# Cross-attention and a routed expert layer: the ring of the routing transposes, the place of the weight splits, and the size of the residual transfers

## The chip, the cores and the metric

The kernel runs on one core of a Trainium2 chip. Its time is the device time in microseconds (us) of one execution; lower is better. The core has TensorE (PE), VectorE (DVE), ScalarE (ACT), GpSimd (POOL), SyncE (SP), which here only issues transfers, and sixteen DMA engines.

## The reference, cut to what matters

```python
x = x + xattn(layernorm(x), ctx_512, ...)         # 16 heads, 4 batches; not touched by the change
z = layernorm(x).reshape(-1, 512)                 # 2048 tokens = 16 tiles of 128
logits = z @ router_w + router_b                  # 8 experts
topk_vals, topk_idx = top_k(logits, 2)
topk_w = softmax(topk_vals)
h = einsum('td,edf->etf', z, expert_w) + expert_b
combined = sum over the two chosen experts of topk_w * silu(h)
y = z + combined @ proj_w + proj_b
out = norm_w * y / sqrt(mean(y * y) + 1e-6)
x = x + out
```

## The kernel before, in words

The attention takes the first 2270 us and is not touched. The function `experts` does the rest, on 16 tiles of 128 tokens, in four stages. Each engine has its own program, written out in order (`@block.tensor`, `@block.scalar` and so on); they meet only through semaphores, and nothing reorders the instructions of one engine. Every fp32 matmul is made of three: each operand is split into a high part (a rounding copy by ACT, `hi`, L1458) and a low part (a subtraction, `low`, L1555 on DVE, L1313 on POOL).

**Routing.** DVE takes the statistics of four tiles at a time (`z_stats`, L1570), ACT normalizes a tile (`z_norm`, L1467), PE transposes it into one of two banks `z_bank` (`turn_z`, L1367), ACT and DVE split the transposed tile (`z_high`, `z_low`) into one of two pairs `zT`, and PE multiplies it with the router's weights (`route`, L1385 and L1387). Between the tiles the eight experts' weights (1 MB each) are split, in the order `SPLIT`: ACT makes every high part (`weights_high`), DVE three low parts, those of `OWN` (`weights_low`, L1555), POOL the other five (L1313). PE waits for all of them ahead of the first expert tile.

**Choice.** DVE picks the two best experts of each token and works out the place of each of the 4096 token-expert pairs in a list sorted by expert. Each expert's pairs take whole tiles of 128, and there are always 39 tiles. `expert_of` says which expert's weights a tile needs.

**Expert tiles.** For each tile t of the 39, POOL gathers 128 rows of z by an indirect DMA (`gather`, L1322), PE transposes them (`turn_rows`, L1367, one tile ahead), ACT and DVE split them, PE makes 12 matmuls of 512 columns (`hidden`), DVE adds the bias (`bias`, L1683), ACT applies silu (`silu`, L1508), and SP stores the tile (`h_scratch`, L1272). The ring for gathered tiles is four deep. Between the tiles POOL makes z + proj_b (`plus`, L1308), and ACT and DVE split `proj_w` (at t = 2 and t = 4).

**Final tiles.** For each of the 16 token tiles, POOL gathers the two expert rows of every token (`fetch`, L1338, ring of five), ACT scales one (`scale_rows`, L1522), DVE adds the other (`combine`, L1701), the sum is transposed and split (`comb_high`, `comb_low`) and multiplied with `proj_w` (`project`). DVE adds `z_plus` (`add_residual`, L1714), ACT squares and sums (`square`, L1532) and takes a root (`y_root`, L1536), DVE scales (`finish`, L1723), and the residual x is added on POOL for two tiles of three (`residual`, L1345) and on DVE for the third (L1727). SP loads the operands `z_plus` and `x_res`, ring of three tiles (`load_residual`, L1256 and L1259), and stores the result (L1287). The load into `x_res` waits for the store of the tile that lay there, and SP issues in order.

## Time and profile before

| | us |
|---|---|
| runs shown: median (lowest to highest of 3) | 2591.81 (2590.31 to 2595.57) |
| the profiled execution, its own time | 2596.24 |
| its span | 2594.3 |
| mean granted TensorE clock | 0.952 |

| engine | busy us (share of the span) |
|---|---|
| PE | 2381.6 (92%) |
| DVE | 1998.8 (77%) |
| ACT | 1626.0 (63%) |
| POOL | 905.4 (35%) |

The profiled execution took 2596.24 us, 1.94 us more than its span and 4.43 us more than the median of the three runs. The shares are averages over the whole program; the changed stages are its last 320 us, so they are read by stretches of the time line below. Times in the rows are counted from the span's start.

### The profile page before, as it was taken

What the parts mean: (1) busy time and instruction counts of PE and PEld (TensorE: products, weight loads), DVE (VectorE), ACT (ScalarE), POOL (GpSimd) and SP (SyncE); (2) the same over time, 40 slices, a digit from 0 to 9 for tenths busy, and PEclk for the clock granted to TensorE, in tenths of its full rate; (3) what the DMA queues carried; (4) which work ended last, traced back from release to release, by engine and by line L of the source; (5) the groups of instructions that cost most, each with busy time, mean ns of one, the idle gap of its engine ahead of it and who ended that gap; (6) DMA issues with size and microseconds to landing.
All of it is one profiled execution on the core that took longest, in us unless ns stands there. A gap on an engine that the chain in (4) does not pass through costs nothing. (4 is left out here: it accounts for less than half of the span.)

```text
span 2594.3 us, 45555 instructions
## 1 busy us (share of the span) xinstructions
PE 2381.6 (92%) x14696; PEld 2133.8 (82%) x14696; DVE 1998.8 (77%) x3989; ACT 1626.0 (63%) x4177; POOL 905.4 (35%) x737
## 2 busy tenths in 40 slices
PE   5999999987999999977999999979999999967976
PEld 3889899975899999966999999858999999865854
DVE  5888888877888888867888888867888888755445
ACT  3766666664777777646777777647677777552333
POOL 1333333312433333302333333313333333232443
PEclk8999999998999999988999999979999999957988
DMA  3222222212222222122222222212222221263766
GB/s 121 67 61 63 63 66 67 59 61 82 57 57 57 57 57 57 39 76 66 57 57 57 57 57 57 79 45 57 58 57 59 58 58 50 111 228 121 240 202 211
DMA packets 116095, 208.28 MB, mean 80 GB/s; under 512 B 15828, under 2 KB 59224, under 8 KB 113816
## 3 DMA queue, kind: packets, MB, share of 16 engines
q1 hardware_dynamic: 109608, 182.53, 23.7%
q0 software_dynamic: 5680, 18.62, 2.5%
q10 hardware_dynamic: 576, 4.19, 0.4%
q8 instruction: 127, 2.08, 0.3%
q14 instruction: 104, 0.85, 0.1%
HBM read 128.15 MB, written 31.20 MB: 61 GB/s over the span
## 5 line engine op out<-in xcount | busy, mean ns | idle before, releaser
L675 ACT ACTIVATE eT_hi<-turn_bank 128x512 fp32r<-128x512 f32 (+1 forms) x1024 | 485.6, 514 | 308.2 <-PE turn_bank L485 304.8
L866 DVE TENSOR_TENSOR eT_lo<-turn_bank,eT_hi 128x512 fp32r<-128x512 f32 (+1 forms) x1024 | 570.2, 583 | 121.7 <-ACT eT_hi L675 119.0
L985 DVE TENSOR_REDUCE mx<-score_bank 128x1 f32<-128x402 f32 (+1 forms) x1024 | 554.4, 567 | 102.1 <-PE score_bank L470 101.3
L747 ACT ACTIVATE e<-score_bank,nmax 128x402 f32<-128x402 f32 (+1 forms) x1024 | 592.0, 595 | 11.6 <-DVE nmax L990 11.6
L485 PE MATMUL turn_bank<-ident,e 128*128 128x128 f32 (+1 forms) x3328 | 465.9, 274 | 14.6 <-DVE eT_lo L866 13.5
L469 PE MATMUL score_bank<-kr,qc_hi 128*128 128x402 f32 (+1 forms) x1024 | 403.1, 394 | 31.9 <-ACT e L747 9.4
L485 PEld LDWEIGHTS turn_bank<-ident,e 128*128 128x128 f32 (+1 forms) x3328 | 389.5, 140 | 46.5 <-issue 11.3
L337 POOL TENSOR_TENSOR wr_lo<-wr_in,wr_hi 128x768 fp32r<-128x768 f32 x64 | 118.1, 1845 | 842.3 <-ACT wr_hi L675 842.3
L470 PE MATMUL score_bank<-kr,qc_lo 128*128 128x402 f32 (+1 forms) x1024 | 356.7, 348 | 0.0
L357 POOL TENSOR_TENSOR straight<-straight,turned_q 128x512 f32<-128x512 f32 x180 | 230.4, 1294 | 216.4 <-DVE turned_q L876 216.4
L337 POOL TENSOR_TENSOR qr_lo<-straight,qr_hi 128x512 fp32r<-128x512 f32 x188 | 241.2, 1298 | 67.4 <-ACT qr_hi L675 65.9
L469 PEld LDWEIGHTS score_bank<-kr,qc_hi 128*128 128x128 f32 x1024 | 196.1, 191 | 70.6 <-ACT e L747 36.3
L506 PEld LDWEIGHTS ctx_bank<-eT_hi,kvl_hi 128*128 128x128 f32 (+1 forms) x1664 | 216.8, 191 | 17.2 <-DVE eT_lo L866 6.7
L506 PE MATMUL ctx_bank<-eT_hi,kvl_hi 128*128 128x256 f32 (+1 forms) x1664 | 222.4, 284 | 8.2 <-DVE eT_lo L866 8.2
L506 PE MATMUL ctx_bank<-eT_lo,kvl_hi 128*128 128x256 f32 (+1 forms) x1664 | 221.0, 283 | 0.0
L506 PEld LDWEIGHTS ctx_bank<-eT_lo,kvl_hi 128*128 128x128 f32 (+1 forms) x1664 | 216.8, 191 | 5.1
L506 PE MATMUL ctx_bank<-eT_hi,kvl_lo 128*128 128x256 f32 (+1 forms) x1664 | 217.7, 281 | 0.0
L506 PEld LDWEIGHTS ctx_bank<-eT_hi,kvl_lo 128*128 128x128 f32 (+1 forms) x1664 | 213.4, 189 | 0.0
L747 ACT ACTIVATION_READ_ACCUMULATOR e<-score_bank,nmax 128x1 f32 x1024 | 211.0, 206 | 0.0
L470 PEld LDWEIGHTS score_bank<-kr,qc_lo 128*128 128x128 f32 x1024 | 197.6, 193 | 8.4 <-issue 3.9
L932 DVE SCALAR_TENSOR_TENSOR x<-turn_bank,recip,x 128x512 f32<-128x512 f32 x256 | 180.4, 744 | 7.4 <-PE turn_bank L401 5.5
L675 ACT ACTIVATE qr_hi<-straight 128x512 fp32r<-128x512 f32 x192 | 121.0, 631 | 63.8 <-POOL straight L357 55.9
(213 smaller groups left out, 4199.6 us busy)
## 6 DMA issues: line engine op xcount, KB each, us to landing
wr_in<-in_w_first SPq DMA_DIRECT2D x64, 384.0 KB, 3.4
kr<-new_keys_hi SPq DMA_DIRECT2D x168, 100.5 KB, 2.2
kr<-new_keys_lo SPq DMA_DIRECT2D x168, 100.5 KB, 2.2
wq_in<-in_w_first SPq DMA_DIRECT2D x64, 256.0 KB, 2.6
wo_in<-wo_scratch SPq DMA_DIRECT2D x48, 256.0 KB, 2.7
h_scratch<-h SPq DMA_DIRECT2D x39, 256.0 KB, 2.8
early_ew<-in_expert_w SPq DMA_DIRECT2D x8, 1024.0 KB, 12.4
kr<-new_keys_hi SPq DMA_DIRECT2D x56, 99.0 KB, 2.2
```

The source lines that it names most:

```text
L337: return nc.gpsimd.tensor_tensor(out, full, f32(high), ALU.subtract)
L357: nc.gpsimd.tensor_tensor(straight[:, m, :], straight[:, m, :], turned_q[:, m, :], ALU.add).then_inc(rope_sum, 1)
L469: nc.tensor.matmul(score_bank[:, c, 0:width], q[0], k, start=True, stop=False)
L470: nc.tensor.matmul(score_bank[:, c, 0:width], q[1], k, start=False, stop=True).then_inc(scores_ready, 1)
L485: mm = nc.tensor.transpose(turn_bank[g % 2][0:rows, i, :], e32[:, lt * P:lt * P + rows], ident[:])
L506: mm = nc.tensor.matmul(out, kvl[kp][0:rows, lt, :], eT[half][ep][0:rows, lt, :], start=(part == 0 and lt == 0), stop=(part == 2 and lt == ...
L675: return nc.scalar.activation(out, in_, ACT.Copy)
L747: nc.scalar.activation(e32[:, lo:lo + width], score_bank[:, c, 0:width], ACT.Exp, bias=nmax[:, at.p, t:t + 1], accum_out=sums[:, at.p, t, ...
L866: return nc.vector.tensor_tensor(out, full, f32(high), ALU.subtract)
L932: nc.vector.scalar_tensor_tensor(x1[:, j, :], out, recip[:, p, j:j + 1], x1[:, j, :], ALU.mult, ALU.add).then_inc(op_done, 1)
L985: nc.vector.tensor_reduce(mx[:, c:c + 1], score_bank[:, c, 0:CHUNKS[c][2]], AX.X, ALU.max).then_inc(max_part, 1)
```

## The change

The four stages are touched as follows.

- **Routing:** the transposes go into the four banks `hid_bank` and the split tiles into four pairs `zTs`, so that PE may transpose three tiles ahead (it was one). ACT splits the weights of experts 0 to 3 here, one of them ahead of the first root, three at the ends of the groups of four; DVE splits none, POOL four.
- **Choice:** one more DVE step makes the number of tiles of each expert at least one, so that tile t never needs an expert above t.
- **Expert tiles:** ACT splits the weights of experts 4 to 7 at t = 0 to 3, DVE the low parts of 4 and 5 at t = 1 and 2, POOL those of 6 and 7 after the gathers of t = 5 and 7. PE waits for an expert's weights at the tile of that number. `proj_w` is split at t = 9 (ACT) and t = 11 (DVE).
- **Final tiles:** `z_plus` and `x_res` are rings of three pairs of tiles. A load and a store move two tiles (512 KB). The first pair is loaded where the three tiles were, the second and third once the last matmul of the expert tiles is done, because they lie in the space of the expert weights. `scale_rows` runs three tiles ahead (it was two), and `combine` stands ahead of `mean_square`.

```diff
-SPLIT = (3, 0, 4, 1, 5, 2, 6, 7)
+AHEAD = 4
-    OWN = (0, 1, 2)
+    OWN = (4, 5)
+    SHARED = (0, 1, 2, 3, 6, 7)
...
+            def load_residual(k):
+                if k >= 3:
+                    sp.wait_ge(s["y_ready"], 2 * k - 4)
+                    sp.wait_ge(s[f"out_stored{k % 3}"], 16 * (k // 3))
+                two = slice(2 * k, 2 * k + 2)
+                sp.dma_start(z_plus[k % 3][:], plus_dram[:, two, :]).then_inc(s[f"res_in{k % 3}"], 16)
+                sp.dma_start(x_res[k % 3][:], x1_dram[:, two, :]).then_inc(s[f"res_in{k % 3}"], 16)
...
-                    for n in range(3):
-                        load_residual(n)
-            for n in range(NT):
-                name, count = added(n)
-                sp.wait_ge(s[name], count)
-                sp.dma_start(out_rows[:, n, :], x_res[n % 3][:]).then_inc(s[f"out_stored{n % 3}"], 16)
-                if n + 3 < NT:
-                    load_residual(n + 3)
+                    load_residual(0)
+            sp.wait_ge(s["hid_ready"], TILES)
+            for k in (1, 2):
+                load_residual(k)
+            for k in range(NT // 2):
+                for n in (2 * k, 2 * k + 1):
+                    name, count = added(n)
+                    sp.wait_ge(s[name], count)
+                sp.dma_start(out_rows[:, 2 * k:2 * k + 2, :], x_res[k % 3][:]).then_inc(s[f"out_stored{k % 3}"], 16)
+                if k + 3 < NT // 2:
+                    load_residual(k + 3)
@@ gpsimd, expert tiles @@
                 gather(t)
+                if t in (5, 7):
+                    weights_low(SHARED[AHEAD + (t - 5) // 2])
@@ tensor, routing @@
             def turn_z(n):
                 pe.wait_ge(s["z_ready"], n + 1)
-                if n >= 2:
-                    pe.wait_ge(s["z_lo"], n - 1)
-                turn(z_bank[n % 2], tile_at(n), s["z_turned"])
+                if n >= 4:
+                    pe.wait_ge(s["z_lo"], n - 3)
+                turn(wide_bank(n), tile_at(n), s["z_turned"])
...
-            turn_z(0)
+            for n in range(3):
+                turn_z(n)
             for n in range(NT):
-                if n + 1 < NT:
-                    turn_z(n + 1)
+                if n + 3 < NT:
+                    turn_z(n + 3)
                 route(n)
@@ tensor, hidden(t) @@
+                if t < E:
+                    if t in OWN:
+                        pe.wait_ge(s["w_lo_dve"], OWN.index(t) + 1)
+                    else:
+                        pe.wait_ge(s["w_lo_pool"], SHARED.index(t) + 1)
...
-            pe.wait_ge(s["w_lo_dve"], len(OWN))
-            pe.wait_ge(s["w_lo_pool"], E - len(OWN))
@@ scalar, expert tiles @@
+                if t < E - AHEAD:
+                    weights_high(AHEAD + t)
-                if t == 2:
+                if t == 9:
@@ scalar, final tiles @@
-            scale_rows(0)
-            scale_rows(1)
+            for n in range(3):
+                scale_rows(n)
             comb_high(0)
@@ vector, choice and expert tiles @@
+            step(nc.vector.tensor_scalar(tiles_of[:], tiles_of[:], 1.0, None, ALU.max))
...
+                if t in (1, 2):
+                    weights_low(OWN[t - 1])
-                if t == 4:
+                if t == 11:
@@ vector, final tiles @@
                 if n + 1 < NT:
                     comb_low(n + 1)
+                if n + 2 < NT:
+                    combine(n + 2)
                 if n >= 1:
                     mean_square(n - 1)
-                if n + 2 < NT:
-                    combine(n + 2)
```

ACT between the first and second group of tiles in the routing, before and after. `z_std` is the root of a group, `zT_hi` the high part of a transposed tile, `ew_hi` that of an expert's weights, `early_x` and `x_late` the tiles that are normalized.

```order
L1458 ACTIVATE zT_hi<-z_bank 128x512 [waits x_z_turned]
L1467 ACTIVATE early_x<-early_x,z_shift,z_rstd 128x512 [waits x_z_bias]
L1458 ACTIVATE ew_hi<-early_ew 128x2048 [waits expert_weights_in3]
L1458 ACTIVATE zT_hi<-z_bank 128x512 [waits x_routed,x_z_turned]
L1467 ACTIVATE early_x<-early_x,z_shift,z_rstd 128x512 [waits x_z_bias]
L1458 ACTIVATE zT_hi<-z_bank 128x512 [waits x_routed,x_z_turned]
L1467 ACTIVATE early_x<-early_x,z_shift,z_rstd 128x512 [waits x_z_bias]
L1463 ACTIVATE z_std<-z_var 128x4 [waits x_z_var]
L1458 ACTIVATE ew_hi<-early_ew 128x2048 [waits expert_weights_in0]
L1458 ACTIVATE zT_hi<-z_bank 128x512 [waits x_routed,x_z_turned]
```

```order
L1475 ACTIVATE zT_hi<-hid_bank 128x512 [waits x_z_turned]
L1484 ACTIVATE early_x<-early_x,z_shift,z_rstd 128x512 [waits x_z_bias]
L1475 ACTIVATE zT_hi<-hid_bank 128x512 [waits x_z_turned]
L1484 ACTIVATE early_x<-early_x,z_shift,z_rstd 128x512 [waits x_z_bias]
L1475 ACTIVATE zT_hi<-hid_bank 128x512 [waits x_z_turned]
L1484 ACTIVATE early_x<-early_x,z_shift,z_rstd 128x512 [waits x_z_bias]
L1475 ACTIVATE ew_hi<-early_ew 128x2048 [waits expert_weights_in1]
L1480 ACTIVATE z_std<-z_var 128x4 [waits x_z_var]
L1475 ACTIVATE zT_hi<-hid_bank 128x512 [waits x_routed,x_z_turned]
```

Of the two splits that stood in and behind a group one is left, and it stands ahead of the root, where ACT waits for the statistics.

POOL from the last splits of the routing to the eighth gather of the expert tiles, before and after.

```order
L1313 TENSOR_TENSOR ew_lo<-early_ew,ew_hi 128x2048 [waits x_w_hi] x4
L1322 DMA zin<-z_scratch,r_token_of 128x512 [waits x_z_turned,x_tokens_ready,x_z_stored1,x_z_stored0]
L1322 DMA zin<-z_scratch,r_token_of 128x512 x3
L1322 DMA zin<-z_scratch,r_token_of 128x512 [waits x_t_turned] x3
L1308 TENSOR_TENSOR z_plus<-z_plus,early_pb 128x512 [waits x_z_back0]
L1322 DMA zin<-z_scratch,r_token_of 128x512 [waits x_t_turned] x2
```

```order
L1325 TENSOR_TENSOR ew_lo<-early_ew,ew_hi 128x2048 [waits x_w_hi] x3
L1333 DMA zin<-z_scratch,r_token_of 128x512 [waits x_z_turned,x_tokens_ready,x_z_stored1,x_z_stored0]
L1333 DMA zin<-z_scratch,r_token_of 128x512 x3
L1333 DMA zin<-z_scratch,r_token_of 128x512 [waits x_t_turned] x2
L1325 TENSOR_TENSOR ew_lo<-early_ew,ew_hi 128x2048 [waits x_w_hi]
L1333 DMA zin<-z_scratch,r_token_of 128x512 [waits x_t_turned]
L1320 TENSOR_TENSOR z_plus<-z_plus,early_pb 128x512 [waits x_z_back0]
L1333 DMA zin<-z_scratch,r_token_of 128x512 [waits x_t_turned]
L1325 TENSOR_TENSOR ew_lo<-early_ew,ew_hi 128x2048 [waits x_w_hi]
```

A split of 2048 columns now stands between the sixth and the seventh gather, and another between the eighth and the ninth.

## Rows read from the trace of the kernel before

**Rows 1.** Busy time by stretch, the whole core, with its column line.

```profile
core 0: us, PE busy (x) PEld busy (x) DVE busy (x) ACT busy (x) POOL busy (x), PEclk, DMA share, GB/s
2276.00:2331.00 55.00, 41.32 (x192) 39.66 (x192) 27.96 (x59) 36.50 (x45) 19.47 (x5) 0.50 0.60 228
2357.00:2494.00 137.00, 130.47 (x624) 105.16 (x624) 56.56 (x83) 50.15 (x80) 57.63 (x55) 0.96 0.66 216
2519.00:2587.00 68.00, 48.09 (x211) 36.07 (x209) 44.63 (x90) 27.12 (x69) 32.83 (x31) 0.94 0.74 236
```

**Rows 2.** PE's time line in the routing: start, duration, what, [idle before <-releaser].

```profile
2282.75 1.11 PE L1367 MATMUL z_bank<-ident,early_x 128*128 128x128 f32 x4
2285.23 1.11 PE L1367 MATMUL z_bank<-ident,early_x 128*128 128x128 f32 x4
...
2295.72 0.38 PE L1385 MATMUL logit_bank<-rw,zT_hi 128*128 128x16 f32 x1 [4.43 <-DVE zT_lo L1555]
...
2321.83 0.38 PE L1385 MATMUL logit_bank<-rw,zT_hi 128*128 128x16 f32 x1 [1.16 <-DVE zT_lo L1555]
...
2330.07 0.35 PE L1387 MATMUL logit_bank<-rw,zT_lo 128*128 128x8 f32 x1
```

**Rows 3.** DVE's and ACT's time lines at the first boundary of two groups.

```profile
2287.62 1.87 DVE L1570 BATCH_NORM_STATS2 z_stats<-x_late 128x6 f32<-128x512 f32 x3
...
2290.84 1.89 ACT L1458 ACTIVATE ew_hi<-early_ew 128x2048 fp32r<-128x2048 f32 x1
...
2292.77 2.29 DVE L1555 TENSOR_TENSOR ew_lo<-early_ew,ew_hi 128x2048 fp32r<-128x2048 f32 x1 [1.43 <-ACT ew_hi L1458]
```

**Rows 4.** DVE's and POOL's time lines at the start of the choice.

```profile
2329.66 4.49 POOL L1313 TENSOR_TENSOR ew_lo<-early_ew,ew_hi 128x2048 fp32r<-128x2048 f32 x1 [1.95 <-ACT ew_hi L1458]
...
2331.51 2.79 DVE L1612 TENSOR_TENSOR level<-logits,r_top 128x128 f32<-128x128 f32 x1
...
2336.11 0.29 DVE L1612 TENSOR_TENSOR level<-rest,r_top 128x128 f32<-128x128 f32 x1
...
2339.69 0.17 DVE L1634 TENSOR_SCALAR r_share<-reach 128x8 f32<-128x8 f32 x1
```

**Rows 5.** Expert tiles: the gathers' landing (source L1322), then time line rows.

```profile
DMA to landing us min/median/max: 3.3/4.4/6.3
...
2368.47 0.94 POOL L1322 DMA_INDIRECT zin<-z_scratch,r_token_of  x1 [4.36 <-PE z_bank L1367]
...
2370.64 0.63 ACT L1508 ACTIVATE h<-h 128x512 f32<-128x512 f32 x1 [0.51 <-DVE h L1683]
...
2380.51 0.60 PE L1367 MATMUL z_bank<-ident,zin 128*128 128x128 f32 x4
```

**Rows 6.** Who waited for whom in the final tiles: total us, times, longest us.

```profile
SPq L1259 <- DMA out_dram<-x_res: 41.9, 13, 4.6
...
DVE y L1714 <- DMA x_res<-x_scratch: 12.1, 7, 2.6
```

**Rows 7.** POOL's and ACT's time lines, first and last of the final tiles.

```profile
2504.98 1.44 POOL L1338 DMA_INDIRECT rows<-h_scratch,r_place_of  x1 [0.30 <-issue]
...
2506.87 0.60 ACT L1458 ACTIVATE zT_hi<-z_bank 128x512 fp32r<-128x512 f32 x1
...
2518.74 1.30 POOL L1345 TENSOR_TENSOR x_res<-y,x_res 128x512 f32<-128x512 f32 x1 [4.52 <-DVE y L1723]
...
2586.96 1.26 POOL L1345 TENSOR_TENSOR x_res<-y,x_res 128x512 f32<-128x512 f32 x1 [4.96 <-DVE y L1723]
```

**Rows 8.** DVE's and PE's time lines within the final tiles.

```profile
2520.66 0.75 DVE L1701 SCALAR_TENSOR_TENSOR rows<-rows,r_w 128x512 f32<-128x512 f32 x1 [0.46 <-ACT rows L1522]
...
2532.97 0.39 PE L1363 MATMUL hid_bank<-pw_hi,zT_lo 128*128 128x512 f32 x1
2536.22 0.66 PE L1367 MATMUL z_bank<-ident,rows 128*128 128x128 f32 x4 [2.87 <-DVE rows L1701]
...
2538.61 0.63 PE L1361 MATMUL hid_bank<-pw_hi,zT_hi 128*128 128x512 f32 x1
```

More of the change, by code:

```diff
@@ L100, in build @@
         expert_inputs = [(place, src, experts_in) for place, src in expert_inputs]
-        for e in SPLIT[:4]:
+        for e in range(AHEAD):
             expert_inputs.append((early["ew"][:, e * KD:(e + 1) * KD, :], expert_w[e], weights_in[e]))
@@ L1165, in experts @@
     zin = [sb(f"zin{i}", [P, D]) for i in range(4)]
-    h = [sb(f"h{i}", [P, D]) for i in range(3)]
-    x_res = [sb("x_res0", [P, D])]
+    h = [sb(f"h{i}", [P, D]) for i in range(4)]
     with ExitStack() as shared:
@@ L1171, in experts @@
         y = [over(shared, f"y{i}", [P, D]) for i in (0, 1)]
+        later = [[over(shared, f"later{k}_{i}", [P, 2, D]) for i in (1, 2)] for k in (0, 1)]
     ew = (sb("ew_hi", [P, E * KD, D], F32R), ew_lo)
@@ L1186, in experts @@
     nw = sb("nw", [P, D])
-    z_plus = [sb(f"z_plus{i}", [P, D]) for i in range(3)]
-    x_res += [sb(f"x_res{i}", [P, D]) for i in (1, 2)]
+    with ExitStack() as shared:
+        zT_more = [tuple(over(shared, f"zT{p}_{half}", [P, KD, P], F32R) for half in ("hi", "lo")) for p in (2, 3)]
+    z_plus = [sb("z_plus", [P, 2, D])] + later[0]
+    x_res = [sb("x_res", [P, 2, D])] + later[1]
+    zTs = zT + zT_more
+    plus_of = lambda n: z_plus[n // 2 % 3][:, n % 2, :]
+    res_of = lambda n: x_res[n // 2 % 3][:, n % 2, :]
     ident, earlier, ones = sb("ident2", [P, P]), sb("earlier", [P, P]), sb("ones", [P, P])
@@ L1238, in _ @@
                 sp.dma_start(four_of(g), x1_dram[:, 4 * g:4 * g + 4, :]).then_inc(s[f"late_in{g}"], 16)
-            for e in SPLIT[4:]:
+            for e in range(AHEAD, E):
                 sp.dma_start(whole_weights(e), expert_w[e]).then_inc(weights_in[e], 16)
@@ L1307, in plus @@
                 pool.wait_ge(s[f"z_back{n % 2}"], 16 * (n // 2 + 1))
[L1308 removed]
+                nc.gpsimd.tensor_tensor(z_plus[0][:, n % 2, :], z_plus[0][:, n % 2, :], pb[:], ALU.add).then_inc(s["plus_ready"], 1)
             def weights_low(e):
[L1311 removed]
+                pool.wait_ge(s["w_hi"], e + 1)
                 hi, lo = split_weights(e)
                 nc.gpsimd.tensor_tensor(lo, whole_weights(e), f32(hi), ALU.subtract).then_inc(s["w_lo_pool"], 1)
[L1315 to L1317 removed]
+            for e in SHARED[:AHEAD]:
+                weights_low(e)
             def gather(t):
@@ L1546, in _ @@
                     square(n - 1)
-                if n + 2 < NT:
-                    scale_rows(n + 2)
+                if n + 3 < NT:
+                    scale_rows(n + 3)
                 if n >= 1:
@@ L1725, in finish @@
                     dve.wait_ge(s["fin_ready"], n + 1)
-                    dve.wait_ge(s[f"res_in{n % 3}"], 32 * (n // 3 + 1))
-                    nc.vector.tensor_tensor(x_res[n % 3][:], y[n % 2][:], x_res[n % 3][:], ALU.add).then_inc(s["dve_out"], 1)
+                    nc.vector.tensor_tensor(res_of(n), y[n % 2][:], res_of(n), ALU.add).then_inc(s["dve_out"], 1)
             dve.wait_ge(s["nw_in"], 16)
```

48 lines of the change are left out of this document (17 added, 31 removed).

## The prediction

> **What bounds the kernel now.** I read first the busy time by stretch. It tells the stages apart: in the routing PE is busy 41 of 55 us at the lower clock (granted 0.50, the 1.2 GHz level), in the expert tiles 130 of 137 us near the upper level (0.96), in the final tiles 48 of 68 us with the DMA engines at 0.74 [rows 1]. So PE bounds the expert tiles: work put among them costs if it holds a tile up. Routing and final tiles have idle time on PE, so there something else ends last. Then the time lines of those two. In the routing, PE takes 2.48 us a tile while it runs (2282.75 to 2285.23) and stands still at the boundaries of the groups of four: 4.43 us before 2295.72, the same again before 2310.41, 1.16 us before 2321.83 [rows 2]. What it waits for is a row of others: statistics of four tiles on DVE, then a high split of weights on ACT, a low split on DVE, and only then the next tile's low part [rows 3]. In the final tiles the table of waits names the ring: SP stood 41.9 us, 13 times, before a load of `x_res`, for the store of the tile that lay there, and the next load and the next store are queued behind; DVE waited 12.1 us in 7 waits for the residual [rows 6]. From the first to the last addition on POOL it is 68.2 us for 15 steps, 4.55 us a tile [rows 7].
>
> **The sum, part by part.** Durations come from the profiled execution, 2596.24 us; that is 4.43 us above the median of 2591.81, so I take the sum off both.
>
> *Routing ring and fewer splits: -12.8 us.* With three tiles transposed ahead, PE leaves the first route with four tiles turned. At the first boundary ACT and DVE have then done the fourth tile's parts by about 2284.6, as the fourth transpose no longer stands behind the second route. The statistics take about 3 us to `z_var`, root and scale 0.7, the two parts 1.3: low part ready near 2289.1. PE has routes 1 to 3 and turns 4 to 7 to do until 2290.9, so it does not wait; the margin is 1.8 us, at the later boundaries more. From 2282.75 [rows 2] there are 12 turns with their routes at 2.48 and three routes alone at about 1.7 (between 2.48 less the turn's 1.11 and 2.48): 34.9 us, end at 2317.6 instead of 2330.4. The split of expert 0 ahead of the first root lies where ACT waits for statistics. Bounds: nothing gained beyond the three waits, -10; -14 if the lone routes are at their short end.
>
> *Choice: -2.3 us.* The first `level` on DVE takes 2.79 us, the second, of the same shape, 0.29 [rows 4]. The long one ends at 2334.30, and POOL's last weight split ran from 2329.66 to 2334.15 [rows 4]. DVE was held until POOL was through. Now POOL's last split of this stage ends long before. That gives 2.5 us back; the step added costs 0.2, as its like on 8 elements (0.17 and the step's wait) [rows 4]. The Trainium skill, "SBUF — State Buffer", section "SBUF: two separate sides", has such a mechanism: an exclusive lock on a shared port, taken for a whole instruction by a GpSimd operation or by a VectorE one with two SBUF inputs. By that rule the trace agrees here, and the reordered `combine` of the final tiles (two SBUF inputs, now sooner behind `finish`) could meet POOL's addition, up to 1.3 us each time; the sum does without that.
>
> *Expert tiles: +7.3 us.* Moved here are four high splits of 1.9 us on ACT, two low ones of 2.3 on DVE and two of 4.5 on POOL [rows 3, 4]. I count from the first gather (2356.76 before). ACT: the first silu ends at 14.5 [rows 5], split of expert 5 to 16.4, high part of tile 3 and silu 1 (which waits for DVE) to 18.8, split of expert 6 to 20.7. The tile's high part queued behind each is late by about as much: tile 4 costs PE 1 us. POOL's split of expert 6 waits for ACT's: 20.7 to 25.2. Behind it in POOL's queue stands the gather of tile 6, now issued at 11.7 (2368.47) [rows 5] and then at 25.3. It lands 3.3 to 6.3 us later, typically 4.4, near 29.4. PE wants it at 23.8 (2380.51) [rows 5], with the 1 us 24.8: 4.5 us of idle. Then `plus`, the gather of tile 7, the split of expert 7 (4.5 us), the gather of tile 8 at about 33.6, landed 38; PE wants it at about 35.8: 2 us more. Later gathers catch up, since POOL needs some 2 us a tile. Sum 7.5; I take 7.3. A wait has a second price: after 2.87 us without work a matmul starts at 0.39 us and stretches to 0.63 [rows 8], a drop to the lower level. If that befalls the tile behind the 4.5 us of idle it costs some 2.5 us, but then it covers the 2 us that PE waits next. `proj_w` at t = 9 and 11 costs what it costs now. Bounds: +3 if the gather lands at its fastest and ACT's delays are absorbed; +14 if every displaced split holds a tile up for its length.
>
> *Final tiles: -8.2 us.* Three terms.
> - The pace. Without the ring DVE's order takes 3.2 us a tile and 0.8 more on each third, where it adds the residual: 3.5. POOL's two gathers (1.25 each with the gap between) and two additions in three give about 3.45 and PE some 3.2. The 0.46 us in which `combine` waited for the scaled rows [rows 8] goes by the two moves. The pair's chain is: store 512 KB (6 to 7 us under load), then two loads (6 to 8), and the ring gives it about 13.5 us at 3.6 a tile, so it is about tight. DMA: at 0.74 busy for 236 GB/s [rows 1] the engines would give about 320; a tile moves 1.31 MB, 4.1 us at the full rate. But six tiles' rows and residuals are in before the first addition, so 15 steps need about 48 us of it. I take 3.75 a tile: 15 x 0.8 = 12.0 us gained. Bounds: 3.5 (-15.8) and 4.55 (nothing).
> - The start. `scale_rows(2)` now stands ahead of the first `comb_high` on ACT. Its second gather is issued at 2504.98 and lands some 3.6 us later, near 2508.6, then 0.7 of scaling; the high part ran at 2506.87 [rows 7] and then runs at 2509.3. The first tile and all behind it are 2.1 to 2.4 us later.
> - The loads of pairs 1 and 2 (2 MB) are issued at the end of the expert tiles, where the DMA engines had little to do, but they run into the first gathers: +1 (0 to 3). The last store is 512 KB instead of 256: +0.7.
>
> Sum of this part: -12.0 + 2.1 + 1 + 0.7 = -8.2 (from -13 to +4).
>
> All: -12.8 - 2.3 + 7.3 - 8.2 = **-16.0 us**. 2596.24 becomes 2580.2; the median becomes **2576** (2575.8).
>
> **The rivals.**
> - *The pairs do not free the final tiles.* The wait of SP is replaced by a longer one, as store and loads are twice as large, and the pace stays at 4.55. For: DMA 0.74 busy, full-rate time of 4.1 a tile near the pace. Against: two of three tiles ran at 3.6 us where the residual was there. Then -15.1 + 7.3 + 3.8 = -4, time 2588.
> - *Every displaced split costs its length.* The expert tiles bound by PE, +14: -9, time 2583.
> - *The routing runs at the upper clock.* With no gaps the granted clock could rise and ACT (1.2 us a tile and the splits) would bound: some 8.5 us less, 2567. Against: PE ran without a gap from 2281.0 to 2291.3 at 0.50 [rows 2], and the mean over the stage is 0.50 [rows 1].
> - *The other side: gathers that come late keep PE at the lower clock in the expert tiles.* Each tile at that level costs 2.5 to 2.7 us more (12 matmuls, 0.24 us more by the record) [rows 8]. PE would wait for a gather, run slowly, and wait again. From six such tiles on the gain is gone; with twelve it is +31, time about 2607. Against: POOL needs 2 us a tile against 3.2, so it gets ahead again after the eighth tile.
> - *The change does not do what it says.* The at-least-one step would add tiles only if an expert had none; 39 are always run, so nothing is added. The ring might give nothing if DVE's statistics alone held PE; the margin of 1.8 us says no. Then -3 for the routing instead of -12.8: 2586.
>
> **How the numbers follow.** Forecast 0.55 (own range 2570 to 2582), full cost of the splits 0.16, pairs free nothing 0.12, upper clock 0.07, ring gives nothing 0.05, late gathers 0.05. A difference of 0.2%, about 5.2 us, is what a measurement of this kernel can tell from no change. Faster by more: the forecast, the splits, the clock, half of the pairs and the ring: 0.86. Within it: the rest of those, 0.09. Slower: 0.05. The range of 8 in 10 takes in the clock's case at one end and that of the pairs at the other: 2566 to 2589.
>
> **What would show it.** Routing: no idle row of over 1 us on PE between the first and the last route, last route some 36.5 us after the first, granted clock 0.50. Choice: the first `level` at 0.29 us. Expert tiles: PE idle some 4 to 5 us before the transposes of tile 6 and some 2 before those of tile 8, on the gathers. Final tiles: first to last addition on POOL 56 us instead of 68.2, `comb_high` of the first tile some 2.4 us later behind its first gather, SP's waits shorter. The forecast is wrong if the pace stays over 4.3 us a tile, if PE shows a low clock over more than two expert tiles, or if PE still waits at the routing's boundaries.

## The result, and the profile after

| kernel | median us (lowest to highest, runs) | ratio to before, 95% interval |
|---|---|---|
| before | 2591.42 (2586.18 to 2595.57, 16) | |
| after | 2584.91 (2579.31 to 2588.59, 16) | 0.9975 (0.9967 to 0.9984) |

The change gains 6.5 us, where 16.0 were forecast. The sign came out as forecast and the time lies within the range (2566 to 2589), but well off the 2576.

The profiled executions differ by more than the medians: the spans are 2594.3 and 2583.0 us. Cut at the same instructions of both, that splits up as follows. Routing is counted from ACT's high part of `rw` to DVE's first step on the logits, the choice to the first gather, the expert tiles to the start of the last bias addition (`h`), and the final tiles from there.

| stage | before | after | difference | forecast |
|---|---|---|---|---|
| attention (not touched) | 2272.2 | 2268.2 | -4.0 | 0 |
| routing | 58.3 | 51.8 | -6.5 | -12.8 |
| choice | 26.2 | 23.9 | -2.3 | -2.3 |
| expert tiles | 135.9 | 142.4 | +6.5 | +7.3 |
| final tiles: to POOL's first addition of `x_res` | 26.0 | 25.8 | -0.3 | +3.1 |
| final tiles: 15 steps, first to last addition | 68.2 | 63.5 | -4.7 | -12.0 |
| final tiles: last addition to the end | 7.3 | 7.4 | +0.1 | +0.7 |
| the five stages behind the attention | 322.1 | 314.8 | -7.3 | -16.0 |

The 4 us of the attention come with code that did not change. In 14 profiled runs of this study it took 2265.9 to 2272.5 us, and before's profile lies at the upper end, with the two others that keep the old place of the splits (experiments 8 and 11). The medians do not show such a difference: take the five stages and the 2 us between a time and its span off them, and 2267 us are left for the attention of before, 2268 for that of after. The five stages, 7.3 us shorter, fit the medians (6.5). So stages are compared below, not spans. Each row is one profile against one; how far a stage spreads with the same code stands ahead of the experiments.

The page of after, part 1:

```profile
PE 2371.5 (92%) x14696; PEld 2125.6 (82%) x14696; DVE 2004.9 (78%) x3989; ACT 1625.4 (63%) x4177; POOL 912.2 (35%) x738
```

The busy time of after by stretch (routing, expert tiles, final tiles; the columns are those of [rows 1]):

```profile
2271.50:2321.00 49.50, 37.87 (x192) 36.74 (x192) 32.17 (x62) 27.07 (x41) 16.91 (x4) 0.53 0.73 276
2340.50:2484.00 143.50, 131.84 (x626) 106.34 (x627) 62.31 (x90) 55.88 (x82) 68.70 (x57) 0.95 0.61 200
2513.00:2576.00 63.00, 45.18 (x207) 34.42 (x205) 44.32 (x89) 26.61 (x68) 33.51 (x31) 0.96 0.66 225
```

PE does the same work. In the routing it still stands idle for a quarter of the stretch, in the expert tiles for 11.7 us instead of 6.5, and in the final tiles the share of the DMA engines fell from 0.74 to 0.66, which speaks against their rate as what sets the pace there now. In the expert tiles the 6.5 us are 5.1 of idle time and 1.4 of busy time (131.84 less 130.47).

**Routing.** The time lines of after (start, duration, engine and line, what, [idle before <-releaser]), PE, then DVE, then POOL:

```profile
2276.53 3.65 PE L1380 MATMUL hid_bank<-ident,early_x 128*128 128x128 f32 x16 [9.95 <-ACT early_x L1484]
2291.51 0.38 PE L1398 MATMUL logit_bank<-rw,zT_hi 128*128 128x16 f32 x1 [4.25 <-DVE zT_lo L1574]
2302.98 0.38 PE L1398 MATMUL logit_bank<-rw,zT_hi 128*128 128x16 f32 x1 [1.20 <-DVE zT_lo L1574]
...
2271.67 3.23 DVE L1596 TENSOR_SCALAR z_var<-z_mv 128x4 f32<-128x4 f32 x1
2278.37 0.17 DVE L1596 TENSOR_SCALAR z_var<-z_mv 128x4 f32<-128x4 f32 x1
2286.45 3.56 DVE L1596 TENSOR_SCALAR z_var<-z_mv 128x4 f32<-128x4 f32 x1
...
2270.37 4.50 POOL L1325 TENSOR_TENSOR ew_lo<-early_ew,ew_hi 128x2048 fp32r<-128x2048 f32 x1 [1.02 <-ACT ew_hi L1475]
2285.48 4.50 POOL L1325 TENSOR_TENSOR ew_lo<-early_ew,ew_hi 128x2048 fp32r<-128x2048 f32 x1 [10.61 <-ACT ew_hi L1475]
```

PE waits 4.25 us at one boundary of two groups, close to the 4.43 of [rows 2]. The reason is new. A step of DVE on four elements a partition, 0.17 us long, takes 3.23 and twice 3.56 us, and it ends (2274.90, 2290.01) as POOL's split ends (2274.87, 2289.98). It stands ahead of the root, and so of the next four tiles. Before, all four took 0.17 (2275.70 to 2305.22), and POOL's splits did not fall on them. Of the three holds, the first is ahead of the first transposes: PE waits 9.95 us there, and 6.89 before.

**Choice.** DVE's first `level`, and the step that was added:

```profile
2320.94 0.29 DVE L1629 TENSOR_TENSOR level<-logits,r_top 128x128 f32<-128x128 f32 x1
...
2327.47 0.17 DVE L1654 TENSOR_SCALAR r_tiles_of<-r_tiles_of 128x8 f32<-128x8 f32 x1
```

The 2.79 us of [rows 4] are gone, as forecast.

**Expert tiles.** PE, POOL (the splits of experts 6 and 7 with the gathers between and behind), and the last of ACT's four high splits:

```profile
2365.36 0.49 PE L1374 MATMUL hid_bank<-ew_hi,zT_hi 128*128 x1 [0.98 <-DVE zT_lo L1574]
2372.22 0.66 PE L1380 MATMUL z_bank<-ident,zin 128*128 128x128 f32 x4 [3.83 <-DMA zin<-z_scratch,r_token_of]
2373.24 0.79 PE L1374 MATMUL hid_bank<-ew_hi,zT_hi 128*128 x1 [0.36 <-issue]
...
2364.10 4.58 POOL L1325 TENSOR_TENSOR ew_lo<-early_ew,ew_hi 128x2048 fp32r<-128x2048 f32 x1 [12.86 <-ACT ew_hi L1475]
2368.84 0.96 POOL L1333 DMA_INDIRECT zin<-z_scratch,r_token_of  x1 [0.16 <-issue]
...
2372.23 4.58 POOL L1325 TENSOR_TENSOR ew_lo<-early_ew,ew_hi 128x2048 fp32r<-128x2048 f32 x1
2376.97 0.96 POOL L1333 DMA_INDIRECT zin<-z_scratch,r_token_of  x1 [0.16 <-issue]
...
2366.90 1.90 ACT L1475 ACTIVATE ew_hi<-early_ew 128x2048 fp32r<-128x2048 f32 x1
```

The gather of tile 6 stands behind POOL's split and comes 25.0 us after the first gather (2343.89; forecast 25.3). PE waits 3.83 us for it (4.5), then runs a tile at the lower clock (its first matmul takes 0.79 us instead of 0.49), which covers the second late gather. Its 12 matmuls take 4.27 us (2373.24 to 2377.51) instead of the 2.88 of an undisturbed tile. About 1 us goes to ACT's displaced high part.

**Final tiles.** Who waited for whom from the first to the last addition, against [rows 6] (total us, times, longest us):

```profile
DVE y_rrms L1742 <- ACT y_rms L1555: 15.7, 15, 3.8
...
ACT rows L1541 <- DMA rows<-h_scratch,r_place_of: 13.4, 7, 3.6
...
SPq L1265 <- DMA out_dram<-later: 12.1, 3, 5.1
...
SPq L1265 <- DMA out_dram<-x_res: 5.5, 2, 3.0
```

The first of these rows in the trace of before:

```profile
DVE y_rrms L1722 <- ACT y_rms L1536: 0.8, 3, 0.3
```

The time lines: the start (POOL's first gather of `rows` behind DVE's last `h`, ACT's first `comb_high`), then ACT and DVE at one tile, then the two longest of DVE's `combine`:

```profile
2486.33 0.69 DVE L1701 TENSOR_TENSOR h<-hid_bank,eb 128x512 f32<-128x512 f32 x1 [2.11 <-PE hid_bank L1376]
...
2490.63 0.94 POOL L1351 DMA_INDIRECT rows<-h_scratch,r_place_of  x1 [16.57 <-DMA h_scratch<-h]
...
2501.31 1.06 ACT L1475 ACTIVATE zT_hi<-z_bank 128x512 fp32r<-128x512 f32 x2
...
2538.30 0.73 ACT L1541 ACTIVATE rows<-rows,r_w 128x512 f32<-128x512 f32 x1 [2.33 <-DMA rows<-h_scratch,r_place_of]
2538.93 0.19 ACT L1555 ACTIVATE y_rms<-y_ms 128x1 f32<-128x1 f32 x1
...
2539.15 0.17 DVE L1742 RECIPROCAL y_rrms<-y_rms 128x1 f32<-128x1 f32 x1 [2.62 <-ACT y_rms L1555]
...
2516.36 1.58 DVE L1721 SCALAR_TENSOR_TENSOR rows<-rows,r_w 128x512 f32<-128x512 f32 x1
...
2544.40 1.58 DVE L1721 SCALAR_TENSOR_TENSOR rows<-rows,r_w 128x512 f32<-128x512 f32 x1
```

SP's wait for stores fell from 41.9 us in 13 times to 17.6 in 5, and DVE's 12.1 us for the residual are gone. In their place DVE waits 15.7 us for ACT's root (0.8 before). (`later` is the name of the second and third pair of both rings.) ACT has `scale_rows(n+3)` ahead of `y_root(n-1)` in its queue, and `scale_rows(n+3)` waits for rows whose gather POOL issues only after an addition. The wait on a transfer for a tile three steps ahead holds up the tile in work: at 2538.30 ACT has waited 2.33 us for rows, and DVE's next step 2.62 us for the root behind them. The pace is 63.5 / 15 = 4.23 us a tile.

### The profile page after: what moved, and what is told of

Same layout as the page of the kernel before. It is cut to its first block and busy times, and to the rows that moved or that the text cites. A ratio compares the mean times of both kernels' runs of the same rounds, so it can differ in the third digit from the quotient of the medians.

```text
span 2583.0 us, 45539 instructions
## 1 busy us (share of the span) xinstructions
PE 2371.5 (92%) x14696; PEld 2125.6 (82%) x14696; DVE 2004.9 (78%) x3989; ACT 1625.4 (63%) x4177; POOL 912.2 (35%) x738
## 3 DMA queue, kind: packets, MB, share of 16 engines
q1 hardware_dynamic: 107176, 182.53, 23.9%
```

## The experiments

Each experiment gives its median time and its ratio to before, run beside it. The median of before was 2591.91 us beside experiments 1, 3, 4 and 6, and 2590.5 beside the others, against 2591.42 in the table above, so differences of times to after are good to about 1 us. All stages below are of profiled executions, in us, in the order routing / choice / expert tiles / start / 15 steps of the final tiles; the end is 7.4 in each. After has 51.8 / 23.9 / 142.4 / 25.8 / 63.5.

A stage is read from one profile of each kernel, so its spread over kernels with the same code in it has to be known. The expert tiles of after, in seven profiles: 140.4 to 145.8. Those with the splits where they stood before, in three: 135.9 to 137.5. The 15 steps with the order of the change, in seven: 61.8 to 63.8; with the old order and the pairs, in four: 56.7 to 58.7. The routing of after, in six: 51.8 each; with the edit of experiment 1, in three: 45.6, 43.8 and 43.8.

**1. POOL's first splits wait for the statistics.**

```diff
                 pool.wait_ge(s["w_hi"], e + 1)
+                if e < 3:
+                    pool.wait_ge(s["z_bias"], e + 2)
```

> The changed kernel, with POOL's low splits of experts 0, 1 and 2 each made to wait until DVE has written the shift of the second, third and fourth group; the split of expert 3 as it was. Theory A (POOL's split holds DVE's small step z_var): the three z_var steps take 0.17 us instead of 3.23, 3.56 and 3.56, PE's idle of 4.25 and 1.20 us between the groups is gone, first to last routing instruction (rw high part to last route) 45.5 us instead of 51.7, and the time falls by about 6 us. Theory B (the step waits for something of DVE's or ACT's own, POOL's split beside it is chance): z_var stays at over 3 us, time within 1 us of the changed kernel.

2577.52 us, ratio 0.9952 (0.9935 to 0.9969); 45.6 / 23.9 / 140.4 / 26.8 / 63.8. DVE's and POOL's rows at the boundary that cost 4.25 us:

```profile
2282.62 0.17 DVE L1598 TENSOR_SCALAR z_var<-z_mv 128x4 f32<-128x4 f32 x1
...
2283.58 4.53 POOL L1327 TENSOR_TENSOR ew_lo<-early_ew,ew_hi 128x2048 fp32r<-128x2048 f32 x1 [3.51 <-DVE z_shift L1604]
```

Theory A held: PE has no idle row between its first transposes and its last route, and the routing takes 45.6 us, where the forecast gave 45.5 (58.3 - 12.8). This hold is 6.2 of the 6.3 us that the routing fell short. It adds up so: the wait ahead of the first transposes is 3.05 us shorter (9.95 to 6.90), those of 4.25 and 1.20 are gone, and PE is busy 2.3 us longer (40.19 instead of 37.87), as its granted clock over the stage is 0.53 without the idle time and 0.56 with it.

**2. POOL's low splits in four pieces of 128x512**, on the changed kernel.

```diff
-                nc.gpsimd.tensor_tensor(lo, whole_weights(e), f32(hi), ALU.subtract).then_inc(s["w_lo_pool"], 1)
+                for k in range(KD):
+                    piece = nc.gpsimd.tensor_tensor(lo[:, k, :], whole_weights(e)[:, k, :], f32(hi[:, k, :]), ALU.subtract)
+                piece.then_inc(s["w_lo_pool"], 1)
```

> The changed kernel with each low split on POOL issued as four instructions of 128x512 instead of one of 128x2048, nothing else. Theory A (DVE's four-element step is held until the POOL instruction that runs has ended, and gets in between two): z_var takes at most 1.2 us instead of 3.2 to 3.6, PE's waits at the second and third boundary shrink from 4.25 and 1.20 to about 2 and 0, routing 47 to 49 us, time 2581. Theory B (POOL keeps the port as long as it has work, or the hold does not come from POOL's instruction at all): z_var as in the changed kernel, 3.2 to 3.6, routing 51.8, time 2584.5. In both the four pieces together take a little longer than 4.5 us.

2577.49 us, ratio 0.9948 (0.9933 to 0.9964); 47.2 / 23.9 / 145.8 / 27.0 / 63.1. The rows at the boundary, POOL, then DVE:

```profile
2282.54 4.96 POOL L1326 TENSOR_TENSOR ew_lo<-early_ew,ew_hi 128x512 fp32r<-128x512 f32 x4 [8.73 <-ACT ew_hi L1477]
...
2283.52 0.32 DVE L1598 TENSOR_SCALAR z_var<-z_mv 128x4 f32<-128x4 f32 x1
...
2284.32 0.73 DVE L1604 SCALAR_TENSOR_TENSOR z_shift<-z_mv,z_rstd 128x4 f32<-128x4 f32 x1
2284.98 0.68 DVE L1576 TENSOR_TENSOR zT_lo<-hid_bank,zT_hi 128x512 fp32r<-128x512 f32 x1
```

Theory A held. The split as a whole takes longer (4.96), yet `z_var` gets in between the pieces: 1.21, 0.17, 0.32 and 0.32 us. `z_shift`, with two inputs in SBUF, is held too, 0.73 instead of 0.16; `zT_lo`, with one input in PSUM and one in SBUF, is not. The two held steps end at 2283.84 and 2285.05, and a quarter and a half of POOL's 4.96 us are over at 2283.78 and 2285.02. So the hold lasts to the end of POOL's running instruction, and it falls on some forms of DVE's steps only. The Trainium skill, "SBUF — State Buffer", section "SBUF: two separate sides", has this mechanism: GpSimd and certain forms of VectorE's instructions share a pair of ports, and whoever starts first has it for its whole instruction. The trace agrees. Of forms with one input, the Trainium skill, "VectorE: DVE Perf Modes", section "Mode 2×_2P — use both read ports for one tensor", says that those with a constant, or plain copies, with SBUF on both sides, can use both read ports. The trace agrees as far as it goes: `z_var` has that form, and it is held at four elements a partition. The expert stage of 145.8 is not the edit's alone: it came the same, with unchanged code in that stage, in experiment 4.

**3. Both moves in the final tiles undone**: `scale_rows` two ahead (and two ahead of the first `comb_high`), behind the squares, and `combine` behind `mean_square`; the pairs stay.

```diff
-                if n + 3 < NT:
-                    scale_rows(n + 3)
+                if n + 2 < NT:
+                    scale_rows(n + 2)
...
-                if n + 2 < NT:
-                    combine(n + 2)
                 if n >= 1:
                     mean_square(n - 1)
+                if n + 2 < NT:
+                    combine(n + 2)
```

> The changed kernel with the order of the final tiles as before: scale_rows two tiles ahead, combine behind mean_square; the pairs stay. Theory A (scale_rows three ahead stands in ACT's queue in front of the root and waits there for a gather): ACT's wait for gathered rows falls from 25.8 us to under 8, the pace of POOL's additions from 4.23 us a tile to 3.8, time 5 to 7 us lower than the changed kernel. Theory B (the DMA engines bound the final tiles, by bytes): the pace stays at 4.1 to 4.3, with the waits at another place, and the time stays. Theory C (the pairs' loads come late): DVE waits for the residual again, some 10 us in total.

2577.17 us, ratio 0.9952 (0.9935 to 0.9968); 51.8 / 23.9 / 142.4 / 25.4 / 56.7. Theory A held: 56.7 / 15 = 3.78 us a tile. The pairs alone give what the forecast took for the change (3.75), and both moves together cost 6.8 us from this profile to that of after; over all profiles (57.8 on average with the old order, 63.1 with the new) it is 5.2. ACT's wait for gathered rows falls from 13.4 us to 0.6, although `scale_rows(n + 2)` still stands ahead of the root: its rows are there. The busy time between the first and the last addition:

```profile
2506.00:2563.00 57.00, 49.44 (x233) 37.56 (x231) 44.17 (x91) 30.66 (x73) 33.22 (x30) 1.00 0.73 241
```

PE runs at the upper level throughout, and the DMA engines are back at 0.73.

**4. The scaled rows still three ahead, but behind the root.**

```diff
-                if n + 3 < NT:
-                    scale_rows(n + 3)
                 if n >= 1:
                     y_root(n - 1)
+                if n + 3 < NT:
+                    scale_rows(n + 3)
```

> The changed kernel with ACT's scale_rows(n + 3) behind y_root(n - 1) instead of ahead of it, all else the same, also the reordered combine. Theory A: the root no longer waits for a gather, so DVE's waits for the root (17.0 us in total now) fall below 8, and the pace to about 3.9, if a little worse than with two tiles ahead since comb_high still stands behind the late gather. Theory B (DMA bound): pace and time as in the changed kernel.

2581.90 us, ratio 0.9959 (0.9945 to 0.9973); 51.8 / 23.9 / 145.8 / 25.8 / 59.7. The pace falls to 3.98, near the 3.9 of theory A but not to the 3.78 of experiment 3. DVE's waits for the root fall from 15.7 us to 4.0; ACT still waits 10.4 for gathered rows, now ahead of `comb_high`.

**5. `scale_rows` two ahead on ACT, `combine` left ahead of `mean_square` on DVE** (the first half of experiment 3's edit alone).

> The changed kernel with the scaled rows made two tiles ahead again on ACT (only two ahead of the first high part), but with DVE's combine left ahead of the mean square, as the change has it. Undoing both gave a pace of 3.78 us a tile and putting the scale behind the root, three ahead, 3.98. Theory A (ACT's order is the whole cause): pace 3.75 to 3.85 us a tile, time 2577.5. Theory B (DVE's combine ahead of the small mean square is a part: the mean square, root, reciprocal and finish of each tile then start up to 0.7 us later, or the combine meets POOL's addition and is held): pace 4.0 us a tile or more, time about 2581, and some combine rows above 1.3 us.

2581.59 us, ratio 0.9968 (0.9957 to 0.9979); 51.8 / 23.9 / 142.1 / 25.7 / 60.4. Theory B held for the pace (4.03 us a tile). DVE's rows on one tile:

```profile
2521.26 0.75 DVE L1721 SCALAR_TENSOR_TENSOR rows<-rows,r_w 128x512 f32<-128x512 f32 x1 [0.80 <-ACT rows L1541]
2521.93 0.14 DVE L1738 TENSOR_SCALAR y_ms<-y_ss 128x1 f32<-128x1 f32 x1
2522.34 0.16 DVE L1742 RECIPROCAL y_rrms<-y_rms 128x1 f32<-128x1 f32 x1 [0.27 <-ACT y_rms L1555]
```

The wait that stands for them, from the first to the last addition (0.7 us in 3 times in experiment 3):

```profile
ACT y_rms L1555 <- DVE y_ms L1738: 11.2, 15, 0.9
```

No `combine` takes over 0.75 us here, against that theory's last point, so the hold by POOL is not its price. Its place is: `combine` waits 0.80 us for ACT, the mean square of 0.14 us stands behind it, and the root and 0.27 us of DVE's waiting come on top. With the old order the root runs beside `combine`. DVE's waits for the root are 4.0 us in all here and 0.8 in experiment 3. So of the 6.8 us ACT's move is 3.1 (63.5 to 60.4) and DVE's 3.7 (60.4 to 56.7). That both cost something also shows in the times (2584.91, 2581.59, 2577.17); the shares hang on one profile each, and profiles of the same code differ by up to 2 us here.

**6. The late low splits all on DVE** (experts 4 to 7, behind the bias at t = 1, 2, 4, 5), none on POOL among the expert tiles.

```diff
-    OWN = (4, 5)
-    SHARED = (0, 1, 2, 3, 6, 7)
+    OWN = (4, 5, 6, 7)
+    SHARED = (0, 1, 2, 3)
...
-                if t in (5, 7):
-                    weights_low(SHARED[AHEAD + (t - 5) // 2])
...
-                if t in (1, 2):
-                    weights_low(OWN[t - 1])
+                if t in (1, 2, 4, 5):
+                    weights_low(OWN[(1, 2, 4, 5).index(t)])
```

> The changed kernel with the low splits of experts 6 and 7 on DVE (t = 4 and 5) instead of on POOL behind the gathers of t = 5 and 7. Theory A (the gather of tile 6 queued behind POOL's split is what stops PE): the idle before the transposes of tile 6 goes, first gather to last bias 137 to 138 us instead of 142.4, time 4 to 5 us lower than the changed kernel. Theory B (ACT's high splits among the tiles cost it, POOL only hides behind them): the stage stays above 141 us, with PE waiting for the low parts instead.

2584.13 us, ratio 0.9962 (0.9947 to 0.9977); 51.8 / 23.9 / 141.8 / 26.2 / 62.8. Theory B held: the stage hardly moves. Two of PE's waits, two rows of POOL, and DVE's split beside the second:

```profile
2366.01 0.49 PE L1372 MATMUL hid_bank<-ew_hi,zT_hi 128*128 x1 [0.95 <-DVE zT_lo L1572]
2370.79 0.49 PE L1372 MATMUL hid_bank<-ew_hi,zT_hi 128*128 x1 [1.30 <-DVE zT_lo L1572]
...
2362.17 3.36 POOL L1320 TENSOR_TENSOR z_plus<-z_plus,early_pb 128x512 f32<-128x512 f32 x1 [5.62 <-DMA z_plus<-z_scratch]
...
2375.38 2.95 POOL L1333 DMA_INDIRECT zin<-z_scratch,r_token_of  x1 [0.15 <-issue]
...
2375.21 2.28 DVE L1572 TENSOR_TENSOR ew_lo<-early_ew,ew_hi 128x2048 fp32r<-128x2048 f32 x1
```

The wait of 3.83 us for a gather is gone, others come in its place. DVE's split also holds POOL: an addition of 1.27 us takes 3.36, beside a split from 2362.11 to 2364.39, and the issue of a gather of 0.96 us takes 2.95 and ends 0.84 us after the split.

**7. ACT's high splits of experts 4 to 7 at the start of the choice**, on top of experiment 6.

```diff
-                if t < E - AHEAD:
-                    weights_high(AHEAD + t)
...
+            for e in range(AHEAD, E):
+                weights_high(e)
             act.wait_ge(s["gap_ready"], 1)
```

> The changed kernel with ACT's high splits of experts 4 to 7 moved from the first four expert tiles to the start of the choice, where ACT stands idle for 9.7 us ahead of the exponential, and all four late low splits on DVE (after tiles 1, 2, 4 and 5). Against the run that had the low splits on DVE alone (expert stage 141.8 us): theory A (ACT's high splits, which stand ahead of a tile's high part four times, are what is left of the price): expert stage 137 to 139 us, choice 23.9, time about 2581. Theory B (the low splits on DVE, 2.3 us each ahead of a tile's low part, are the price): expert stage 141 to 142 us, time about 2584. In neither should the exponential of the choice be later.

2579.97 us, ratio 0.9966 (0.9955 to 0.9977); 51.8 / 23.9 / 137.3 / 26.9 / 63.7. ACT in the choice:

```profile
2312.08 7.30 ACT L1473 ACTIVATE ew_hi<-early_ew 128x2048 fp32r<-128x2048 f32 x4
2319.40 1.28 ACT L1515 ACT_TABLE_LOAD   x1
2323.14 0.22 ACT L1515 ACTIVATE r_ratio<-r_gap 128x16 f32<-128x16 f32 x1 [2.46 <-DVE r_gap L1642]
```

Theory A held. The high splits lie in ACT's idle time, the exponential still waits for DVE, and 4.5 us of the stage's length are gone (141.8 to 137.3). One profile each would not carry this, since the same code spread over 5.4 us. What carries it is that both profiles with this edit, 137.3 here and 136.4 in experiment 12, lie below all of the others with late splits (140.4 to 145.8). The high splits were not moved without the low ones, so what that alone would give is not shown.

**8. Every weight split where it stood before**, on the changed kernel (`SPLIT`, `OWN` = 0, 1, 2 at DVE's boundaries, the rest on POOL, all high splits in the routing).

> The changed kernel with every weight split where it stood before (three low splits on DVE at the boundaries of the routing, five on POOL, all high splits on ACT in the routing); ring of four, step of the choice, pairs and final order as changed. Theory A (the late splits are no gain: what they take out of the routing and the choice they give back among the expert tiles): expert stage 136 us as before instead of 142.4, choice 26.4, and the routing stays near the 51.8 of the changed kernel (50 to 53), since the ring's lead of three tiles covers a low split of 2.3 us on DVE; sum of the stages some 5 us lower, time about 2580. Theory B (the ring alone does not cover DVE's splits): routing 56 to 58 us, expert stage 136, choice 26.4, time about 2587, so the late splits bring a little. In both, z_var of four elements is held only where a split of POOL falls on it.

2576.73 us, ratio 0.9945 (0.9927 to 0.9964); 50.8 / 23.9 / 136.2 / 26.2 / 61.8. PE's waits in the routing:

```profile
2285.55 0.38 PE L1397 MATMUL logit_bank<-rw,zT_hi 128*128 128x16 f32 x1 [1.00 <-DVE zT_lo L1568]
2294.70 0.38 PE L1397 MATMUL logit_bank<-rw,zT_hi 128*128 128x16 f32 x1 [3.83 <-DVE zT_lo L1568]
2306.31 0.38 PE L1397 MATMUL logit_bank<-rw,zT_hi 128*128 128x16 f32 x1 [1.34 <-DVE zT_lo L1568]
```

Theory A held, with one miss: the choice came to 23.9, not 26.4, since POOL's last split now ended at 2323.61, ahead of DVE's first `level` at 2324.27. Beside before, whose splits it shares, the ring alone takes 7.5 us off the routing and 2.3 off the choice. Moving the splits as the change does took 1.0 us the wrong way in the routing and 6.3 in the expert tiles: a loss of some 7 us, and 8.2 by the medians.

**9. Two banks instead of four**, with the repair of experiment 1 (transposes into `z_bank[n % 2]`, one tile ahead).

> The kernel whose POOL splits of experts 0 to 2 wait until the statistics of the next four tiles are through (routing 45.6 us), now with the ring of the transposes cut back to two banks and one tile ahead. It tells what part of the routing's gain is the ring's. Theory A (the ring carries it, as the forecast argued: statistics of about 3 us, root and parts stand in front of the next tile at each boundary, and only a lead of three tiles covers them): a wait of PE of 2 to 2.5 us at each of two boundaries comes back, routing 50 us, time about 2582. Theory B (the splits that left DVE and ACT were what held PE): routing 45.6 to 47 us, time about 2578.

2583.61 us, ratio 0.9972 (0.9962 to 0.9983); 49.7 / 23.9 / 142.9 / 26.7 / 62.8. Theory A held in size, not in place: 4.1 us of the routing are the ring's even with the splits moved, but PE's waits there are three of 1.57, 0.92 and 0.91 us, not two of 2 to 2.5.

**10. Experiments 1 and 3 together.**

> The changed kernel with both repairs at once: POOL's first splits wait for the statistics, and the scaled rows are made two tiles ahead, behind the squares, as before. Theory A (the two causes are independent, each in its own stage): routing 45.6 us, final pace 3.78 us a tile, stage sum 300 to 302 us, time 2571, which is close to what the forecast gave for the change as it stands if its expert tiles cost what they do. Theory B (a common part, for instance in the profiles' own spread): time above 2574.

2571.52 us, ratio 0.9928 (0.9913 to 0.9942); 43.8 / 23.9 / 142.8 / 25.9 / 58.0. Theory A held: the two causes add up, 13.4 us below after, and below the 2576 that was forecast. The routing's 1.8 us below experiment 1 come with the same code and a mean granted clock of 0.57 instead of 0.53; experiment 12 has the same 43.8 at 0.57. So a part of the 13.4 us may be the clock's; what raised it there is not shown.

**11. Experiments 8 and 3 together.**

> Every weight split where it stood before, with the ring of four, the pairs, and the scaled rows two tiles ahead behind the squares: the change without its late splits and without its new order in the final tiles. Theory A (both parts cost, and do so apart): routing 51 us, choice 23.9, expert stage 136, pace 3.8 us a tile, sum 301 us, time 2571, the same as the kernel that keeps the late splits but repairs the routing. Theory B (the pace of the final tiles hangs on something of the run with late splits): pace above 4.0 and time above 2574.

2572.82 us, ratio 0.9926 (0.9911 to 0.9942); 50.8 / 23.9 / 137.5 / 25.2 / 58.7. Theory A held. With the hold repaired, late splits (10) and early ones (11) come out alike: what they take out of the routing they give back among the expert tiles.

**12. All repairs**: experiments 1, 3, 6 and 7.

> All repairs at once: POOL's first splits behind the statistics, ACT's high splits of experts 4 to 7 at the start of the choice, the late low splits all on DVE, scaled rows two tiles ahead behind the squares. Theory A (each repair keeps its worth, since each lies in its own stage): routing 44 to 46 us, choice 23.9, expert stage 137, pace 3.8 us a tile, sum of the stages 295 to 297 us, time 2566. Theory B (the repair of the routing puts off POOL's splits so far that they reach into the choice or the first gathers): choice or expert stage 2 us or more above the run without it, time 2570.

2565.24 us (2564.63 to 2570.33), ratio 0.9907 (0.9892 to 0.9922); 43.8 / 23.9 / 136.4 / 25.6 / 58.0. Theory A held. This beats both kernels, the changed one by 19.7 us, or 17.6 by the two ratios. Beside experiment 10, what 6 and 7 add is 6.4 us in the expert tiles and 6.3 in the time. Its stretches of routing, expert tiles and final tiles:

```profile
2270.00:2314.00 44.00, 37.50 (x192) 36.77 (x192) 24.55 (x67) 35.34 (x46) 19.09 (x8) 0.57 0.85 330
2338.00:2474.00 136.00, 130.63 (x624) 105.23 (x624) 65.06 (x87) 49.18 (x79) 61.60 (x55) 0.96 0.67 219
2500.00:2558.00 58.00, 45.10 (x211) 33.91 (x209) 44.09 (x90) 27.46 (x69) 32.73 (x31) 0.98 0.75 245
```

The expert tiles take the 136 us of before, with four low splits among them, and the final tiles have the DMA share of before, 0.75, at 3.86 us a tile instead of 4.55.

## Why the prediction was wrong, by its own steps

By its own last sign the forecast was wrong: PE still waited at the routing's boundaries (4.25 and 1.20 us).

**Routing, -12.8 forecast, -6.5 measured: the step "The statistics take about 3 us to `z_var`" failed.** It was read from a trace in which no split of POOL fell on `z_var`. The ring's lead itself was right: without the hold the stage takes 45.6 us (experiment 1). But the change moves each high split of ACT to the end of a group, so POOL's low split, released by it, runs while DVE takes the statistics of the next one (2285.48, with DVE's `z_stats` from 2283.54). The forecast read this very hold in the choice, credited its removal and weighed it for `combine`, and did not ask which other steps of DVE POOL's moved splits would meet. The margin of 1.8 us could not take a hold of 3.4 us.

**Choice, -2.3: as forecast**, by the row that it named.

**Expert tiles, +7.3 forecast, +6.5 measured.** The size and the order of events held: gather of tile 6 at 25.0 us after the first, a wait of 3.83 us, one tile at the lower clock, the second late gather covered. The account of the cost did not: the step "tile 4 costs PE 1 us", all that the forecast gave ACT's high splits, is too small, and the wait on the gather of tile 6, "4.5 us of idle", is not a cost whose removal alone pays. Experiment 6 shows that without POOL's splits the stage is still 141.8, and experiment 7 that 4.5 us of this go with the high splits. The shares are not simply additive: one delay hides another, and the largest wait in the trace was not the one whose removal paid. That the sum came near the measured 6.5 was in part luck. The tile at the lower clock cost 1.4 us and not the 2.5 of the forecast, as its last matmuls were back at 0.39 us.

**Final tiles, -8.2 forecast, -4.9 measured.** Two terms missed, in opposite directions.
- *The pace, -12.0 forecast, -4.7 measured.* The failed step is "The 0.46 us in which `combine` waited for the scaled rows goes by the two moves". For the pairs the reading was right (3.78 to 3.91 us a tile in the four profiles with the old order, 3.75 forecast). The two moves were taken for a small gain; they cost 6.8 us from profile to profile, 5.2 on average. For ACT's move the forecast did not name what is queued behind the new wait: `y_root` of the tile in work. For DVE's, it left out that `mean_square` releases the root, so every tile pays for what stands ahead of it.
- *The start, +2.1 and +1 forecast, -0.3 measured.* ACT's first `comb_high` did come later behind its first gather: 10.7 us instead of 8.1 (2506.87 in [rows 7], the first gather at 2498.73), so the mechanism is there (+2.5). Against it, the last store of `h` landed sooner: from the last bias to the first gather 4.3 us instead of 6.0. The first addition came 10.8 us behind `comb_high` instead of 11.9. Over 14 runs the start lies between 25.2 and 27.0, so a term of 1 us here can't be told from spread: whether the loads of the pairs cost anything stays open.
- The hold of `combine` by POOL's addition, which the sum left out, came in two tiles (1.58 us instead of 0.75): 1.7 us in all at most.

**The rivals.** None of them is what happened. The time came near that of "the pairs do not free the final tiles" (2588), and its numbers would have passed for an explanation; experiment 3 excludes it. "Every displaced split costs its length" gave +14 for the expert tiles and is excluded by the 6.5. The granted clock in the routing stayed low (0.53), and only one expert tile ran slowly behind a gather. Holding of DVE by POOL in the routing should have been a rival, with the 2.79 us of [rows 4] as its price three times over.

**Two sums of the prediction do not come out.** The chances listed for "faster by more" add up to 0.89, not 0.86. Twelve matmuls at 0.24 us more by the record are 2.9 us, not 2.5 to 2.7. Neither changes the forecast.

## What to carry to other kernels

When an instruction of POOL is moved, list which steps of DVE it will now lie beside, the smallest ones first: three steps of four elements, each of which releases a root, cost 6.2 us here. On an in-order queue, work for a later tile may stand ahead of the small step that the tile in work waits for only as long as its own operand has landed: the scaled rows stood there two tiles ahead and waited 0.6 us in all, three ahead they waited 13.4. And one change with four parts is four changes: here the ring and the pairs gained 18.6 us (experiment 11), the moves beside them took 12.1 of it back, and only undoing one at a time told them apart.

## What the runs showed of the hardware

- A POOL subtraction of 128x2048 (4.5 us) held DVE's constant-operand step of 128x4 for 3.1 to 3.4 us, to POOL's own end; cut into four pieces it held it for 0.15 to 1.0 us and cost 0.46 us more itself. BATCH_NORM steps (0.67 us beside POOL, 0.68 alone) and an operation with one input in PSUM (0.68) were not held.
- The hold works the other way too, and reaches the issue of an indirect DMA: 2.95 us instead of 0.96 while DVE subtracted two tensors in SBUF (experiment 6).
- The expert stage of one and the same code took 140.4 to 145.8 us. PE waited 8.8 us for gathers in the profile of 140.4 and 10.9 in one of 145.8; what makes a gather late in one execution and not in the next stays open. The attention spread over 6.6 us.
